# Attention values multiplied two key tiles at a time, in a fused attention and expert kernel

**Trace summary.** The page is one execution under the profiler, slowest core; times in us unless marked ns, Lnnn a source line. Parts: engine busy times, 40 slices in busy tenths (PEclk is TensorE's granted clock), DMA queues, the critical chain, the costliest instruction groups (busy, mean ns, idle before and its releaser), DMA issues.

```text
span 2052.9 us, 29756 instructions
## 1 busy us (share of the span) xinstructions
PE 1910.1 (93%) x9758; PEld 1180.6 (58%) x9759; DVE 1123.9 (55%) x2216; ACT 854.0 (42%) x1576; POOL 815.6 (40%) x962
## 2 busy tenths in 40 slices
PE   5899999999899999999988989999789999999996
PEld 2334444444344444444433348888667888888885
DVE  5688877878887788787897742223111111111111
ACT  2566666656566565566655551111111111111110
POOL 2122322232444232364225524445465444555442
PEclk8999999999999999999999999999999999999998
DMA  3412222221222222222121246455555555665552
GB/s 87 74 55 94 78 77 80 94 71 63 86 77 74 77 77 74 68 79 86 64 76 53 74 133 166 125 149 127 92 123 124 131 148 152 157 154 149 137 147 29
DMA packets 197482, 204.26 MB, mean 99 GB/s; under 512 B 49960, under 2 KB 156448, under 8 KB 197344
## 3 DMA queue, kind: packets, MB, share of 16 engines
q1 hardware_dynamic: 165184, 164.74, 25.7%
q0 software_dynamic: 31360, 37.38, 11.1%
q10 hardware_dynamic: 800, 0.39, 0.1%
HBM read 115.37 MB, written 35.82 MB: 74 GB/s over the span
## 4 chain that ended last, share of the span: by engine, by line
PE 63%; DMA 14%; DVE 9%; issue 6%; ACT 4%; POOL 3%; SPq 0%; ACTq 0%; POOLq 0%; DVEq 0%
PE s L439 17%; PE s L599 14%; PE misc L439 13%; DMA out<-prob,meta 13%; PE pv L439 9%; PE pv L612 7%; DVE mx L1175 4%; ACT prob L829 1%; PE s L589 1%; POOL slots_scratch L1385 1%; ACT qk L762 1%; DVE xn L949 1%; PE misc L489 1%; DVE stats L939 1%; POOL rstd L1337 1%
## 5 line engine op out<-in xcount | busy, mean ns | idle before, releaser
L1175 DVE TENSOR_REDUCE mx<-s 128x1 f32<-128x512 f32 x1024 | 674.5, 681 | 215.0 <-PE s L439 207.3
L829 ACT ACTIVATE prob<-s 128x512 f32<-128x512 f32 x1024 | 593.9, 598 | 453.6 <-PE s L439 451.5
L439 PE MATMUL s<-stacks 101*128 101x512 bf16 (+1 forms) x2048 | 602.1, 387 | 52.4 <-DVE mx L1175 23.5
L599 PE MATMUL s<-xin,wup 128*128 128x256 f32 x2272 | 505.6, 379 | 0.0
L599 PEld LDWEIGHTS s<-xin,wup 128*128 128x128 f32 x2272 | 430.7, 190 | 59.7 <-issue 1.5
L1422 POOL DMA_INDIRECT out<-prob,meta x142 | 225.7, 1590 | 383.7 <-DMA out<-prob,meta 181.7
L439 PEld LDWEIGHTS s<-stacks 101*128 101x128 bf16 (+1 forms) x2048 | 185.8, 100 | 324.5 <-DVE mx L1175 108.5
L861 ACT ACTIVATE xc<-s 128x512 f32<-128x512 f32 x142 | 84.8, 597 | 535.3 <-PE s L599 535.3
L1183 DVE TENSOR_TENSOR qk<-xc,s 128x512 f32<-128x512 f32 x142 | 97.6, 688 | 365.2 <-PE s L599 365.2
L439 PE MATMUL pv<-prob,vau 128*32 128x512 f32 x2048 | 275.0, 609 | 10.0 <-ACT prob L829 8.6
L612 PE MATMUL pv<-wos,qk 128*128 x1136 | 261.5, 383 | 0.9 <-DVE qk L1183 0.9
(11 more groups left out here) (174 smaller groups left out, 1364.8 us busy)
## 6 DMA issues: line engine op xcount, KB each, us to landing
stacks<-parts SPq DMA_DIRECT2D x762, 64.0 KB
wup<-in_L_ffn_wg SPq DMA_DIRECT2D x71, 512.0 KB, 4.3
wup<-in_L_ffn_wp SPq DMA_DIRECT2D x71, 512.0 KB, 5.4
xin<-in_L_attn_x SPq DMA_DIRECT2D x16, 512.0 KB, 4.1
xres<-in_L_attn_x SPq DMA_DIRECT2D x16, 512.0 KB, 4.0
xn_scratch<-xn SPq DMA_DIRECT2D x16, 512.0 KB
out<-xres SPq DMA_DIRECT2D x16, 512.0 KB, 4.3
wos<-in_L_ffn_wo SPq DMA_DIRECT2D x16, 256.0 KB, 2.7
```

Of the source, the lines that this page charges most:

```text
L439: return nc.tensor.matmul(o, l, r, start=start, stop=stop)
L599: last = nc.tensor.matmul(o[half][:, part * TILE:(part + 1) * TILE], wup[:, r % RING, which, k, (2 * half + part) * P:(2 * half + part + 1 ...
L829: nc.scalar.activation(prob[:, t % 2, u % GH, :], s2[:, u % 2, :], ACT.Exp).then_inc(exp_done, 1)
L1175: nc.vector.tensor_reduce(mx[:, g % 2, s % TT, s // TT:s // TT + 1], s1[:, s1_bank(g * STEP + s), :], AX_X, ALU.max)\
```

**Old kernel.**

- median of 3 runs: 2044.73 us (2041.78 to 2046.27)
- profiled execution: 2054.6 us, its span 2052.9 us
- TensorE matmuls busy: 1910.1 us (93%)
- TensorE weight loads busy: 1180.6 us (58%)
- VectorE busy: 1123.9 us (55%)
- ScalarE busy: 854.0 us (42%)
- GpSimd busy: 815.6 us (40%)
- mean granted clock of TensorE: 0.979
- value products, pv from prob and vau: 275.0 us busy, 2048 records

**Computes.**

```python
x = L0_attn_x                                   # (16, 512, 256)
# attention on layernorm(x), H = 16 heads of D = 16
scores = jnp.einsum('bhqd,bhkd->bhqk', q, k) * scale
scores = scores.at[:, :, 0, -1].set(NEG)
scores = scores.at[:, :, -1, 0].set(NEG)
weights = jax.nn.softmax(scores, axis=-1)
out = jnp.einsum('bhqk,bhkd->bhqd', weights, v)
...
x = x + jnp.einsum('bne,fe->bnf', out, Wo)
# experts on h = layernorm(x): E = 8, FF = 512, top 2 of gates balanced by 3 Sinkhorn rounds
g = jax.nn.relu(jnp.einsum('btd,edf->btef', h, wg))
p = jnp.einsum('btd,edf->btef', h, wp)
all_out = jnp.einsum('btef,efd->bted', g * p, wo)
...
return x + expert_out
```

**Patch.**

`weigh_values` takes two key tiles in one burst, at unit 10 of a step (tiles 0 and 1) and at unit 2 of the next (tiles 2 and 3), instead of one tile at units 6, 10, 14 and 2. The probabilities of tiles 2 and 3 are written into the places 2 and 3 of the ring `wup`, so that those two places get their first expert weights only after the last value product. Twelve of the jobs in `MISC` and the routing steps move by one or a few units, and VectorE's reading of `pv` moves one unit later.

```diff
 MISC = [
-    ("max_rows", 3, "act", "prev", (3,)),
-    ("q_proj", 1, "act", "cur", (0, 1, 3, 4)),
+    ("max_rows", 3, "act", "prev", (4,)),
+    ("q_proj", 1, "act", "cur", (0, 1, 4, 5)),
...
-    ("router", 0, "dve", "routed", (10, 11)),
-    ("k_proj", 1, "act", "cur", (12, 13, 15, 16)),
-    ("v_proj", 0, "dve", "cur", (22, 23, 24, 26)),
+    ("router", 0, "dve", "routed", (11, 12)),
+    ("k_proj", 1, "act", "cur", (13, 14, 15, 16)),
+    ("v_proj", 0, "dve", "cur", (21, 22, 23, 25)),
...
-    ("v_proj", 1, "dve", "cur", (30, 31, 32, 34)),
-    ("x_cols", 0, "act", "next", (36,)),
+    ("v_proj", 1, "dve", "cur", (30, 31, 32, 36)),
+    ("x_cols", 0, "act", "next", (37,)),
...
-    ("q_proj", 0, "act", "next", (40, 41, 42, 43)),
-    ("k_proj", 0, "act", "next", (46, 47, 48, 49)),
+    ("q_proj", 0, "act", "next", (40, 41, 44, 45)),
+    ("k_proj", 0, "act", "next", (45, 46, 47, 48)),
...
-    ("att_out", 0, "dve", "prev", (54, 55, 56, 57)),
-    ("att_out", 1, "dve", "prev", (58, 59, 60, 61)),
+    ("att_out", 0, "dve", "prev", (52, 53, 54, 55)),
+    ("att_out", 1, "dve", "prev", (56, 57, 60, 61)),
...
-        u = max(UNITS_A_BATCH * (first + count + 1) + 13 + (LATE if n == LAST_GROUP else 0), free)
+        u = max(UNITS_A_BATCH * (first + count + 1) + 14 + (LATE if n == LAST_GROUP else 0), free)
...
+        prob_odd = wup[:, RING // 2:, :, :, :].rearrange("p r a k n -> p r (a k n)").rearrange("p r (j n) -> p r j n", j=GH)
...
+        def prob_of(t):
+            return prob[:, t, :, :] if t < 2 else prob_odd[:, t - 2, :, :]
...
-            def weigh_values(b, g, t):
-                pe.wait_ge(exp_done, b * UNITS + g * STEP + GH * (t + 1))
-                if t == 0:
+            def weigh_values(b, g, pair):
+                pe.wait_ge(exp_done, b * UNITS + g * STEP + 2 * GH * (pair + 1))
+                if pair == 0:
                     wait(pe, o_read, b * GROUPS + g)
-                if g == 0 and t % 2 == 0:
-                    wait_emptied(pe, ("v_proj", t // 2, b))
-                for j in range(GH):
-                    last = mm(pv[32 * j:32 * j + 32, :], vau[:, t, GH * g + j, :], prob[:, t % 2, j, :],
-                              t == 0, t == TT - 1)
+                if g == 0:
+                    wait_emptied(pe, ("v_proj", pair, b))
+                for t in (2 * pair, 2 * pair + 1):
+                    for j in range(GH):
+                        last = mm(pv[32 * j:32 * j + 32, :], vau[:, t, GH * g + j, :], prob_of(t)[:, j, :],
+                                  t == 0, t == TT - 1)
                 last.then_inc(pv_part, 1)
...
                         if s == 2 and do3:
-                            weigh_values(b3, g3, TT - 1)
-                        if s in (6, 10, 14) and do2:
-                            weigh_values(b2, g2, (s - 6) // 4)
+                            weigh_values(b3, g3, 1)
+                        if s == 10 and do2:
+                            weigh_values(b2, g2, 0)
...
-                if u % GH == 0:
-                    wait(act, pv_part, (b * GROUPS + g) * TT + t - 1)
-                nc.scalar.activation(prob[:, t % 2, u % GH, :], s2[:, u % 2, :], ACT.Exp).then_inc(exp_done, 1)
+                if u % (2 * GH) == 0:
+                    wait(act, pv_part, (b * GROUPS + g - 1) * 2 + t // 2 + 1)
+                nc.scalar.activation(prob_of(t)[:, u % GH, :], s2[:, u % 2, :], ACT.Exp).then_inc(exp_done, 1)
...
-                dve.wait_ge(pv_part, (n + 1) * TT)
+                dve.wait_ge(pv_part, (n + 1) * 2)
...
-            TURN_AT = (3, 3, 4, 3)
+            TURN_AT = (4, 4, 5, 4)
...
-                for r in range(RING):
+                for r in range(RING // 2):
                     load_up(r, r)
...
+            sp.wait_ge(pv_part, B * GROUPS * 2)
+            for r in range(RING // 2, RING):
+                load_up(r, r)
```

More of the change, by code:

```diff
@@ L957, in job @@
                 if name == "v_proj":
-                    wait(dve, pv_part, ((b - 1) * GROUPS + GROUPS - 1) * TT + 2 * arg + 2)
+                    wait(dve, pv_part, ((b - 1) * GROUPS + GROUPS - 1) * 2 + arg + 1)
                     last = nc.vector.tensor_tensor(
```

**Effect.** New time over old: 1.003, so close to no change.

The changed kernel takes 2048.97 us (median of 20 runs, 2042.49 to 2057.99), the kernel before 2042.81 us (20 runs, 2036.63 to 2051.74). The ratio is 1.003, with a 95% interval of 1.0017 to 1.0042: slower by 6 us, or 0.3%, where 2019 us had been forecast.

What follows compares the result with a forecast made beforehand. TensorE was taken to set attention's pace, VectorE close behind. Removing 128 bursts at 0.34 us saves 43 us, of which 60%, about 26 us, was counted, with the moves at nothing: 2019 us, range 2001 to 2043.

Steps and rivals of the forecast that it cites:

- the later wait for probabilities: Attention: the wait keeps its distance of about two units, so it should cost nothing.
- the buffers in the weight ring: Weight ring during attention: its buffers are free then, so using them should cost nothing.
- the late loads: Two weight ring places loaded late are needed only two expert tiles later, so should cost nothing.
- these moves should cost nothing: Said of the later probabilities wait, the weight ring buffers and two ring places loaded late: no cost.
- hardly runs dry: VectorE during a burst of about 1.86 us: three banks of scores hold about 1.8 us of work.
- forecast to idle some 0.65 us: ScalarE during a long burst: two banks, about 1.2 us of work; affordable, being busy 85.14 of 140 us.
- The price of a burst: TensorE in attention: each burst removed saves 0.14 + 0.10 + 0.10 = 0.34 us.
- its share that reaches the end: Of TensorE's 43 us saving, 60%, about 26 us, shortens the kernel, for stretches where TensorE is last.
- the 0.10 us ahead: The pair of scores ahead of a value burst takes 0.53 us instead of 0.43.
- The 0.10 us behind: The pair of projections behind a value burst also takes 0.53 us instead of 0.43.
- the 43 us worked out: TensorE's whole saving in attention: 128 bursts removed at 0.34 us each.
- The stated way to a slower kernel: Attention: starved ScalarE and VectorE hold back scores 0.5 us a burst, 64 us, giving about 2065 us; slower had chance 0.13.

**Why the prediction was wrong.**

- **The main cause.** The joined bursts meet two moved places. The second value projection's last piece was moved from unit 34 to 36 and the first input transposes from unit 36 to 37. So VectorE empties the projection's bank at unit 37 instead of 35, behind its reading of `pv`, which the same change moved to unit 37. The burst of unit 34, now 1.86 us long, leaves VectorE dry for 1.54 us and with three maxima to catch up. The second input transposes, at unit 38, need that bank, and TensorE waited for it 17.3 us in all (13 times, mostly 0.89 us, once 6.5 us). In batches 6 and 10 a routing product waited there instead (1.76 us each), the transposes behind it waited 1.35 us more, and in batch 6 the granted clock was 0.62 over these 8 us, so most of them at the lower of its two levels (0.50, 1.2 GHz). With the two places put back and everything else kept, the transposes' wait was 1.0 us and the kernel took 2026.9 us, against 2049.0 us with the whole change and 2042.9 us for the kernel before. In attention TensorE had been busy 29.5 us less with the change but stood 27.6 us longer (107.6 us instead of 80.0); with the two places back it stood 86.1 us. That the two places cost the time is shown by this run. How it came about is read from the traces, and not wait by wait: batches 6 and 10 together became 12 us shorter, while batch 14 was no shorter without its 6.5 us wait (95.6 us with it, 95.9 without).
- **The step that failed** is that the sum put the moved jobs and the later reading of `pv` at nothing, without a reason. It weighed only the later wait for probabilities, the buffers in the weight ring and the late loads, and said that "these moves should cost nothing"; the eleven moved rows of `MISC` (eleven, not twelve, as the diff shows) do not occur in it. Each half of the change is faster by itself: joined bursts with the old places took 2025.9 us (ratio to the kernel before 0.9912), the moved places with the old bursts 2038.5 us (0.9961). Together they are slower (1.003). The trace of the moves alone shows why the transposes hardly waited there: a short burst at unit 38 covered VectorE's emptying of the bank, and the joined schedule has no burst there. The transposes' wait came once (4.1 us) instead of 13 times. The routing product's wait in batches 6 and 10 was there with the old bursts as well (3.3 us in the two), but these batches took 74.7 and 78.5 us with them, and 80.0 and 81.8 us with the joined bursts.
- **VectorE "hardly runs dry"** was wrong as well. The three banks of scores do not carry it over a burst: in batch 3 it idled 1.54 us during a joined burst, 0.68 us during a single one at the same place. ScalarE, forecast to idle some 0.65 us, idled 1.74 us at the joined one. The idle time by itself did not harm: with the two places back VectorE idled 2.07 us there and the kernel was faster. It harmed where a wait of TensorE hung on what VectorE did next.
- **The price of a burst was right, its share that reaches the end a bit high.** Two tiles take 1.86 us in one burst, 2.00 in two, and the 0.10 us ahead is saved too (the pair of scores there takes 0.53 us instead of 0.43). The 0.10 us behind is paid only where a projection follows the burst (0.54 us); scores that followed one took 0.45 us. From 60 to 1210 us a projection stood straight behind 131 bursts before, about half of them, and behind 72 joined ones with the old places, so this term is some 6 us where 13 us had been counted. Of the 43 us worked out, the joined bursts alone brought about 18 us, 42% instead of the 60% assumed; that kernel, at 2025.9 us, lies within the forecast range. The Trainium skill's page "TensorEngine Tiling (Array Packing)", Key Properties, states that changing the tiling mode drains TensorE. The trace agrees in kind: the pair of scores ahead of a value burst takes 0.53 us instead of 0.43.
- **The stated way to a slower kernel**, starved VectorE and ScalarE holding back the scores wherever bursts are long, is not what happened: with the same long bursts and the old places the kernel is 18 us faster than before, and the scores' matmuls waited for VectorE's maxima 23.4 us in its attention, against 17.8 us before: 6 us more, where 64 us had been feared. The transposes' bank was the place, and the scores behind the transposes that waited for it had to wait too. The Trainium skill's page "TensorE: Matmul & The Clock Gate", Part 2, step-by-step, states that only weight loads are pulled ahead and that matmuls stay in program order. The trace agrees: in batch 3 the transposes started at 271.07 us, after their wait, and the scores behind them only at 271.57 us.
- **What stays open.** The two places were not tried one by one, nor was the later reading of `pv` by itself. Put back, they give 0.9926, while the two halves' ratios multiply to 0.9912 x 0.9961 = 0.987; whether the rest is another meeting of the same kind, spread, or noise is not settled. Batch 14 is one place to look. With the moved places it is 94.7 to 95.9 us long, whether the bursts are single, joined, or joined with the two places back, against 85.6 us before and 83.6 us with joined bursts and the old places. Why the moves alone gain 5.6 us by the medians was not tested. The traces offer one reason: a projection stood straight behind 131 value bursts before and behind 71 with the moves alone, which at 0.10 us each is 6 us, an estimate from these counts. The single traces show attention 1190.0 us long before and 1188.1 us after, so the last 6 us of the verdict rest on the timed runs and cannot be found in the traces. Part of them may lie in the granted clock. Its median was 0.97 in the 20 timed runs of the changed kernel (0.964 in the run of 2057.99 us, 0.975 in that of 2042.49 us), and 0.979 (0.973 to 0.982) in the 32 runs of the kernel before that were timed beside the other kernels. What share it has is not shown.

**What to carry to other kernels.**

When a burst on TensorE is joined or moved, list what the old burst was covering: for each job behind it, which bank it needs, which engine empties that bank, and what that engine has ahead of it in its own order. Here the jobs' places and the bursts' length each looked harmless, and neither made the kernel slower alone; price such edits together, and put the emptying of a bank that TensorE needs next ahead of reads that can wait.

**What the hardware showed beyond that.**

The granted clock fell to its lower level (0.50, 1.2 GHz) in the middle of a busy stage, behind a short pause. In the changed kernel, 438 to 460 us, busy times by engine and then, behind GpSimd's, the granted clock; and the PE timeline's row of the pause:

```profile
438.00:446.00 8.00, 6.10 (x42) 2.96 (x35) 6.23 (x14) 4.49 (x9) 4.62 (x4) 1.00 0.25 80
446.50:453.00 6.50, 5.32 (x20) 1.92 (x22) 4.72 (x15) 3.35 (x7) 2.42 (x4) 0.50 0.44 148
453.50:460.00 6.50, 6.50 (x47) 4.33 (x40) 4.17 (x7) 3.18 (x6) 0.00 (x0) 1.00 0.00 0
```

```profile
444.88 1.08 PE L444 MATMUL misc<-ex,ones 128*128 128x32 f32 x8 [1.90 <-ACT parts L768]
```

One pause of 1.90 us went before, in a stretch in which TensorE was busy 6.10 of 8 us. The next 6.5 us ran at the lower level, so a wait behind which the clock falls costs more than its own length. The mean clock of attention does not tell these two traces apart, though: 0.97 after the change, 0.96 in the faster kernel with the two places back.
